# Routed rows kept in one DRAM region per expert, ranks by a segmented scan, row addresses from a table, and a new order of the first stage

### What does this kernel compute?

```python
xn = layernorm(x)
# s: a linear recurrence over time with a complex diagonal lam, then a small MLP and a layer norm
u = einsum('btd,edh->ebth', xn, W_in) + b_in            # in_r, in_i, o
h = scan over t of h[t] = lam * h[t-1] + gamma * (in_r + i in_i)[t]
out = h.real @ W_mid[0] + b_mid[0] - (h.imag @ W_mid[1] + b_mid[1]) + o
y = gelu(out @ w1_w + w1_b) @ w2_w + w2_b + out
s = layernorm(y) * ln_g + ln_b
# g: a mixture of experts, top one of 8 per token
one_hot = one_hot(argmax(xn @ Wg + bg), 8)
g = silu(einsum('etd,te->td', gelu(xn @ W1[e]) @ W2[e], one_hot))
return x + s * g
```

### What does the change do?

- The sorted array has a region of 8192 rows for each expert, and region 0 for dummy rows. A token's row is the number of its region times 8192 plus its rank in its expert. Only the 128 rows behind each expert's last row are written with dummy rows (eight small DMAs at addresses known after routing); the five filling DMAs ahead of routing and the wait for them are gone. The expert weights are laid out in the order of the regions.
- Ranks: a segmented scan over the one-hot array on VectorE and two accumulating matmuls take the place of the earlier matmuls, the counts, the paddings and the scan of bases.
- A table holds one row address per tile. SyncE reads it twice per tile (row address, expert from its upper bits), TensorE once per tile.
- The first stage is reordered: two tiles of each group are normalised on ScalarE and two on GpSimd, the rotated weights' cross products go from GpSimd to ScalarE, the reciprocal deviations come in other groups, the products of the blocks' weights are formed between the transposes, and there are 28 filler matmuls instead of 86.

The core of the diff (parts left out: the orders of ScalarE and VectorE that follow the same pattern, buffers and constants):

```diff
+    REGION = 8192
+    ACT_J = CH // 2
+    GROUPS = ((0, 1), (1, 3), (3, 6), (6, 8))
     SP_LOADS, ACT_LOADS = (0, 2, 4, 6), (1, 3, 5, 7)
     STD_AFTER = (1, 5, 9)
     PE_GROUPS, DVE_GROUPS = (0, 1, 2, 4, 5, 6), (3, 7)
-    WARM = 10
-    WARM_FIRST = 16
-    WARM_CARRY = 56
+    WARM = 4
+    WARM_FIRST = 24
...
-    xs_dram = nc.dram_tensor("sorted_rows", (NTILE * P, RW), F32, kind="Internal").ap()
+    xs_dram = nc.dram_tensor("sorted_rows", ((E + 1) * REGION, RW), F32, kind="Internal").ap()
...
+        def tile_row(eng, t):
+            return eng.value_load(addr[0:1, t:t + 1], min_val=0, max_val=E * REGION + NTOK)
+        def weights_of(row):
+            return ((row >> 13) & (E - 1)) * H
+        def wait_rstd(eng, bb):
+            g = [lo <= bb < hi for lo, hi in GROUPS].index(True)
+            if g:
+                eng.wait_ge(rstd_ready, g)
+            else:
+                eng.wait_ge(rstd0_ready, 1)
...
-            rounds = NTILE // RING
-            whole = rounds * RING * P
-            for u in range(RING):
-                sp.dma_start(xs_dram[0:whole, :].rearrange("(i u p) c -> u p i c", u=RING, p=P)[u],
-                             fill[:, u, :].unsqueeze(1).broadcast_to([P, rounds, RW])).then_inc(filled, 16)
-            sp.dma_start(xs_dram[whole:NTILE * P, :].rearrange("(u p) c -> p u c", p=P),
-                         fill[:, 0:NTILE - rounds * RING, :]).then_inc(filled, 16)
+            sp.dma_start(xs_dram[0:P, :], fill[:, :]).then_inc(pad_out, 16)
             sp.dma_start(down_w[:, :], down_dram).then_inc(down_in, 16)
-            def expert_weights(t, e):
+            sp.wait_ge(pad_at_ready, 1)
+            for i in range(E):
+                row = sp.value_load(pad_at[0:1, i:i + 1], min_val=REGION, max_val=E * REGION + NTOK)
+                sp.dma_start(xs_dram[bass.ds(row, P), :], fill[:, :]).then_inc(pad_out, 16)
+            def expert_weights(t):
                 if t >= URING:
                     sp.wait_ge(up_done, t - URING + 1)
-                sp.dma_start(up_t[:, t % URING, :], up_dram[:, bass.ds(e[t % 8], H)]).then_inc(upw_ld[t % URING], 16)
-            sp.wait_ge(tex_ready, 1)
-            e = experts(sp, 0)
+                sp.dma_start(up_t[:, t % URING, :], up_dram[:, bass.ds(weights_of(tile_row(sp, t)), H)]
+                             ).then_inc(upw_ld[t % URING], 16)
+            sp.wait_ge(addr_ready, 1)
             for t in range(URING):
-                expert_weights(t, e)
+                expert_weights(t)
+            sp.wait_ge(pad_out, 16 * (E + 1))
             sp.wait_ge(sorted_out, 16 * NT)
             sp.wait_ge(carry_ready, 4)
             for t in range(NTILE):
                 if t >= XRING:
                     sp.wait_ge(xsT_ready, t - XRING + 1)
-                sp.dma_start(xs_in[:, t % XRING, :], xs_dram[t * P:(t + 1) * P, :]).then_inc(xs_ld[t % XRING], 16)
+                sp.dma_start(xs_in[:, t % XRING, :], xs_dram[bass.ds(tile_row(sp, t), P), :]).then_inc(xs_ld[t % XRING], 16)
                 if t >= XRING:
-                    u = t - XRING + URING
-                    if u % 8 == 0:
-                        e = experts(sp, u // RING)
-                    expert_weights(u, e)
+                    expert_weights(t - XRING + URING)
             for u in range(NTILE - XRING + URING, NTILE):
-                if u % 8 == 0:
-                    e = experts(sp, u // RING)
-                expert_weights(u, e)
...
-            for bb in range(2):
-                n = slice(bb * CH, (bb + 1) * CH)
-                pool.wait_ge(stat_ready, bb + 1)
-                mark(G.tensor_scalar(std[:, n], mv[:, n, 1], EPS, None, ALU.add))
-                link(G.tensor_scalar(nmr[:, n], mv[:, n, 0], -1.0, None, ALU.mult))
-                link(G.tensor_tensor(rstd[:, n], std[:, n], neg_half[:], ALU.pow))
-                G.tensor_tensor(nmr[:, n], nmr[:, n], rstd[:, n], ALU.mult).then_inc(rstd0_ready, 1)
+            n = slice(0, CH)
+            pool.wait_ge(stat_ready, 1)
+            mark(G.tensor_scalar(std[:, n], mv[:, n, 1], EPS, None, ALU.add))
+            link(G.tensor_scalar(nmr[:, n], mv[:, n, 0], -1.0, None, ALU.mult))
+            link(G.tensor_tensor(rstd[:, n], std[:, n], neg_half[:], ALU.pow))
+            G.tensor_tensor(nmr[:, n], nmr[:, n], rstd[:, n], ALU.mult).then_inc(rstd0_ready, 1)
             def normalise(bb):
-                if bb >= 2:
-                    pool.wait_ge(rstd_ready, bb // 2)
+                wait_rstd(pool, bb)
                 for j in range(ACT_J, CH):
                     n = bb * CH + j
-                    last = G.tensor_scalar(xn[:, n, 0:D], x_sb[:, bb, j, :], mv[:, n, 0:1], rstd[:, n:n + 1],
-                                           ALU.subtract, ALU.mult)
+                    last = G.tensor_scalar(xn[:, n, 0:D], x_sb[:, bb, j, :], rstd[:, n:n + 1], nmr[:, n:n + 1],
+                                           ALU.mult, ALU.add)
...
+            normalise(0)
             pool.wait_ge(cs_ready, 1)
             link(G.tensor_scalar(pw[:, 1:3, 1, 1], pw[:, 1:3, 0, 1], mag[:, 0:1], None, ALU.mult))
             link(G.tensor_scalar(pw[:, 0, :, 1], pw[:, 2, :, 1], -1.0, None, ALU.mult))
             extend_pw(1)
-            normalise(0)
             extend_pw(2)
+            G.tensor_scalar(glam[:, :, :], pw[:, :, 1, :], pexp[:, 2:3], None, ALU.mult).then_inc(lam_ready, 1)
             normalise(1)
-            G.tensor_scalar(glam[:, :, :], pw[:, :, 1, :], pexp[:, 2:3], None, ALU.mult).then_inc(lam_ready, 1)
-            normalise(2)
-            pool.wait_ge(wT_ready, 1)
-            for l in range(1, CH):
-                G.tensor_scalar(tvp[:, l - 1, 0, :], wT[:, 1, :], pw[:, 2, 1, l:l + 1], None, ALU.mult)
-                last = G.tensor_scalar(tvp[:, l - 1, 1, :], wT[:, 1, :], pw[:, 1, 1, l:l + 1], None, ALU.mult)
-                if l == CH - 1:
-                    last.then_inc(tvp_ready, 1)
-                normalise(l + 2)
-            for bb in range(CH + 2, NB):
-                normalise(bb)
             pool.wait_ge(wmid_in, 16)
             G.tensor_scalar(gw[:, 0, :], wm[:, 0, :], pexp[:, 2:3], None, ALU.mult)
@@ -515,13 +509,25 @@
             mark(G.tensor_tensor(lamb[:, :, :], lamt[:, 0, :, :], lamt[:, 1, :, :], ALU.add))
             pool.wait_ge(pool_step, count[0])
             G.tensor_tensor(lamt[:, 0, :, 0:2], lamb[:, :, 0:2], lamb[:, :, 2:4], ALU.add).then_inc(gw_ready, 1)
+            normalise(2)
+            normalise(3)
+            normalise(4)
             pool.wait_ge(gw_ready, 1)
             mark(G.tensor_tensor(vbias[:, 0:2], lamt[:, 0, :, 0], lamt[:, 0, :, 1], ALU.add))
             link(G.tensor_copy(tab[:, :, 1], pw[:, :, 0, CH]))
-            n = 1
+            def extend_tab(n):
+                extend(tab, [tabt[:, i, :, 0:n + 1] for i in range(2)], n)
+            extend_tab(1)
+            normalise(5)
+            normalise(6)
+            extend_tab(2)
+            normalise(7)
+            n = 4
             while n < K:
-                extend(tab, [tabt[:, i, :, 0:n + 1] for i in range(2)], n)
+                extend_tab(n)
...
+            def cross_terms(l):
+                act.wait_ge(lam_ready, 1)
+                S.mul(tvp[:, l - 1, 0, :], wT[:, 1, :], pw[:, 2, 1, l:l + 1])
+                S.mul(tvp[:, l - 1, 1, :], wT[:, 1, :], pw[:, 1, 1, l:l + 1]).then_inc(tvp_ready, 1)
+            normalise(0)
+            deviation(1)
+            upper_x(0)
+            normalise(1)
+            act.wait_ge(wT_done, 1)
+            S.copy(wT[:, :, :], ps_wT[:, 0:2 * D]).then_inc(wT_ready, 1)
+            normalise(2)
+            act.wait_ge(wT_ready, 1)
+            cross_terms(1)
+            upper_x(1)
+            deviation(2)
+            cross_terms(2)
+            cross_terms(3)
+            normalise(3)
+            upper_x(2)
+            upper_x(3)
+            normalise(4)
+            normalise(5)
+            deviation(3)
+            upper_x(4)
             act.wait_ge(vT_done, 1)
             S.copy(v_h[:, 0, :, :], wi[:, 0:2, :])
             S.copy(v_h[:, 1:3, :, :], ps_vT[0][:, :])
             S.copy(v_h[:, 3, :, :], ps_vT[1][:, 0:2 * D]).then_inc(vH_ready, 1)
+            normalise(6)
+            upper_x(5)
+            normalise(7)
+            upper_x(6)
+            upper_x(7)
+            act.wait_ge(m0_ready, 1)
+            S.copy(m_h[:, 0, :], m_0)
+            S.copy(m_h[:, 1:CH, :], ps_m[:, D:CH * D]).then_inc(mH_ready, 1)
...
-            link(V.tensor_tensor(cand, cand, e_minus[:].unsqueeze(1).broadcast_to([P, NT, E]), ALU.mult))
-            link(V.tensor_reduce(pick[:], cand, AX_X, ALU.min))
-            V.tensor_tensor(onehot, pick[:].unsqueeze(1).broadcast_to([P, E, NT]),
-                            e_minus[:].unsqueeze(2).broadcast_to([P, E, NT]), ALU.is_equal).then_inc(onehot_ready, 1)
-            dve.wait_ge(m_done, 1)
-            V.tensor_tensor(m_0, ps_m[:, 0:D], wi[:, 2, :], ALU.add).then_inc(m0_ready, 1)
```

(203 more changed lines are left out.)

86 lines of the change are left out of this document (40 added, 46 removed).

### What did one profiled run look like?

How to read it: one execution, slowest core, us unless ns; L and a number is a source line. 1 busy time by engine, 2 the same in 40 slices (tenths; PEclk the granted TensorE clock), 3 DMA queues, 4 the chain that set the end, 5 groups by cost and what they waited for, 6 DMA issues and landing times.

```text
span 184.0 us, 3845 instructions
## 1 busy us (share of the span) xinstructions
PE 165.3 (90%) x1111; PEld 136.5 (74%) x1111; DVE 115.9 (63%) x425; ACT 82.2 (45%) x174; POOL 108.3 (59%) x175
## 2 busy tenths in 40 slices
PE   0188999999999999999999999999999999995691
PEld 0077999888743578654899999999999999961240
DVE  1978667899999994236666656565665656110760
ACT  3779975100074631548543544444454444510132
POOL 6789988268778778781048687745446454560000
PEclk9999999999999999999999999999999999999569
DMA  5999990001111112815386667767777754003968
GB/s 178 353 280 233 183 363 39 0 29 44 44 44 44 59 49 78 265 47 114 88 232 205 201 208 198 207 203 213 198 205 219 207 175 149 29 13 104 304 201 304
DMA packets 26276, 29.01 MB, mean 158 GB/s; under 512 B 3456, under 2 KB 17922, under 8 KB 26128
## 3 DMA queue, kind: packets, MB, share of 16 engines
q1 hardware_dynamic: 21584, 23.24, 45.9%
q0 software_dynamic: 2272, 4.27, 6.6%
q10 hardware_dynamic: 2400, 1.25, 2.5%
HBM read 19.75 MB, written 9.45 MB: 159 GB/s over the span
## 4 chain that ended last, share of the span: by engine, by line
PE 79%; POOL 6%; DMA 5%; issue 3%; DVE 3%; ACT 2%; POOLq 0%; SPq 0%; DVEq 0%
PE bank L1197 19%; PE bank L1210 18%; PE bank L1007 6%; PE bank L1009 6%; PE bank L1008 6%; PE bank L1236 4%; PE bank L1130 4%; PE bank L1123 3%; PE bank L1107 3%; DMA xn<-gate_rows 2%; PE bank L1186 2%; PE bank L1140 2%; PE bank L1025 2%; POOL xn L469 2%; PE bank L1024 2%
## 5 line engine op out<-in xcount | busy, mean ns | idle before, releaser
L554 POOL DMA_INDIRECT gate_rows<-rot,token x39 | 38.4, 985 | 37.5 <-DVE rot L946 31.6
L540 POOL DMA_INDIRECT sorted_rows<-xn,slot x32 | 33.8, 1055 | 13.9 <-issue 9.4
L1197 PE MATMUL bank<-xsT,up_t 128*128 128x128 f32 x312 | 41.3, 276 | 0.4 <-issue 0.3
L1210 PE MATMUL bank<-down_w,hT 128*128 x312 | 41.2, 275 | 0.2 <-issue 0.2
L1197 PEld LDWEIGHTS bank<-xsT,up_t 128*128 128x128 f32 x312 | 37.9, 192 | 0.9 <-DVE token L940 0.9
L1210 PEld LDWEIGHTS bank<-down_w,hT 128*128 128x128 f32 x312 | 37.9, 192 | 0.4 <-issue 0.4
L701 ACT ACTIVATE hT<-bank 128x512 f32<-128x512 f32 x39 | 23.3, 597 | 28.0 <-PE bank L1197 28.0
L946 DVE SCALAR_TENSOR_TENSOR rot<-th,bank 128x128 f32<-128x128 f32 x39 | 11.2, 287 | 30.1 <-ACT th L704 29.4
L643 ACT ACTIVATE blk<-bank,obias 128x512 f32<-128x512 f32 x8 | 5.5, 688 | 27.4 <-PE bank L1107 18.6
L704 ACT ACTIVATE th<-bank 128x128 f32<-128x128 f32 x39 | 10.8, 278 | 12.7 <-PE bank L1210 11.7
L916 DVE SCALAR_TENSOR_TENSOR s_sb<-s_sb,frstd,b_row 128x128 f32<-128x128 f32 x32 | 11.3, 352 | 1.1
(11 more groups left out here) (203 smaller groups left out, 323.3 us busy)
## 6 DMA issues: line engine op xcount, KB each, us to landing
up_t<-w_dram SPq DMA_DIRECT2D x39, 256.0 KB
xs_in<-sorted_rows SPq DMA_DIRECT2D x39, 66.0 KB, 3.2
sorted_rows<-fill SPq DMA_DIRECT2D x4, 594.0 KB, 10.6
x_sb<-x_dram SPq DMA_DIRECT2D x8, 256.0 KB, 3.8
down_w<-w_dram SPq DMA_DIRECT2D x1, 2048.0 KB, 13.3
out_dram<-x_sb SPq DMA_DIRECT2D x8, 256.0 KB, 2.3
xn<-gate_rows SPq DMA_DIRECT2D x4, 256.0 KB, 5.2
xn<-gate_rows ACTq DMA_DIRECT2D x4, 256.0 KB, 6.3
```

Source lines behind the costliest of these rows:

```text
L540: G.indirect_dma_start(out=xs_dram, out_offset=bass.IndirectOffsetOnAxis(ap=slot[:, n:n + 1], axis=0), in_=xn[:, n, :], in_offset=None).th ...
L554: G.indirect_dma_start(out=gate_dram, out_offset=bass.IndirectOffsetOnAxis(ap=token[:, t:t + 1], axis=0), in_=gate[:, t % GRING, :], in_of ...
L1197: last = mm(ps_up[t % 2][:, c * P:(c + 1) * P], up_t[:, t % URING, c * P:(c + 1) * P], xsT[:, t % 2, :], start=True, stop=True)
L1210: last = mm(dst, hT[:, t % RING, c * P:(c + 1) * P], down_w[:, bass.ds(e + c * D, D)], start=(c == 0), stop=(c == HC - 1))
```

### How fast was the old version?

| | |
|---|---|
| time, median of 3 runs | 187.32 us (186.43 to 187.91) |
| profiled execution, its own time | 185.68 us |
| its span | 184.0 us |
| PE busy | 165.3 us, 90% of the span, x1111 |
| DVE busy | 115.9 us, 63%, x425 |
| ACT busy | 82.2 us, 45%, x174 |
| POOL busy | 108.3 us, 59%, x175 |
| chain of waits, by engine | PE 79%, POOL 6%, DMA 5%, issue 3%, DVE 3%, ACT 2% |

### What did the forecast say?

TensorE was taken to bound the kernel almost throughout. Later logits (1.4 us) against shorter routing put the carried products about 0.8 us earlier; the sum, 0.8 to 2 us less, gave 185.8 us, range 181.5 to 189.0 us.

### Did it help?

Run time went up by 8.5%.

| | before | after |
|---|---|---|
| time, median of 10 runs each | 187.33 us (186.16 to 189.27) | 205.19 us (201.99 to 212.98) |
| ratio, 95% interval | | 1.0849 (1.0796 to 1.0903) |
| profiled execution | 185.68 us, span 184.0 us | 207.59 us, span 205.8 us |

The change made the kernel slower by 8.5%, about 16 us.

The account below looks back on a forecast made before the run.

Parts of the forecast that it names:

- the strongest way to a slower kernel: Expert stage, SyncE: two address reads per tile at 0.95 us each, 2.67 us against 1.9 us, about 210 us; slower: chance 0.21.
- The 39 tiles stay bound by TensorE: Expert stage: its 39 tiles of 1.9 us each would stay bound by TensorE.
- GpSimd's term: First stage: sixteen tiles normalised instead of eight at 0.82 us each, adding 6.6 us; tables at about 34 us.
- The logits' term: First stage: last group normalised only at about 27.5 us, logits ending near 30.5 us, 1.4 us later than before.
- fewer fillers: Early on, TensorE: fewer filler matmuls could cost clock; covered by the upper end of the range, 189.0 us.
- Routing became shorter: Routing on VectorE: counts, paddings and bases leave, about 2.5 us, against a 0.7 us scan; rotation near 37.0 us.
- the removed fill of the DRAM array: Filling DMAs ahead of routing: they overlapped other work, so no gain was counted for removing them.

### Why the kernel became slower, and why the prediction missed it

The prediction was 185.8 us, in a range of 181.5 to 189.0 us, from a first stage about 1 us shorter and an expert stage that TensorE goes on bounding. The measured times are 187.33 us before and 205.19 us after, with a ratio of 1.0849 (1.0796 to 1.0903), about 16 us.

- **The main cause.** SyncE reads the row address table twice per tile, for the row load and for the weight load, and each read brings a range test with it. That takes SyncE 2.35 us per tile, where TensorE needs 1.89 us, so SyncE became the limit of the expert stage, which lengthened from 72.6 to 91.4 us in the profiled executions; 0.46 us more for each of 31 tiles (the first eight are loaded ahead) makes 14 us. With one read per tile in place of two, and all else as in the changed kernel, the time fell to 190.3 us (1.0137 of the kernel before, 1.0061 to 1.0213); with both reads kept but without range tests, on SyncE and on TensorE, to 188.76 us (1.0029, 0.9979 to 1.0079). The reads put alone into the kernel before took it to 207.97 us (1.1068). So the second read with its test is needed for the loss, and the two reads suffice for it.
- **The step that failed.** The prediction named this as the strongest way to a slower kernel, with 2.67 us per tile and about 210 us, and then set it aside. It took the 0.95 us by which one row load of the kernel before was longer than the others (1.37 us against 0.42 us) for the price of reading the packed word, held the word's eight extractions to be part of it, and charged less than half: at most 0.77 us of issues and 0.95 us of reads, 1.72 us, which is 0.2 us under TensorE's pace. The mis-sized term is SyncE's work between the issues, 1.67 us instead of at most 0.95 us. A read with its range test takes 0.57 us, if it costs the same ahead of both loads, and the two of them 1.14 us; the rest of the gaps, put down to the addresses, is 0.34 us ahead of a weight load and 0.19 us ahead of a row load. The sum had no term for the addresses, although the 0.34 us stood in the trace before as the gap between a row load and a weight load without a wait. With two issues of 0.34 us that makes the 2.35 us.
- **The price came from a row without a read.** The kernel before reads its word between a row load and a weight load, in every eighth tile, and the long row load is not next to such a place. Where the word was read, the gap was 0.91 us with eight values formed from it, as in the changed kernel with one. So the extractions, for which the price was halved, showed no price there. That the full price, 2.67 us, would have come nearer is luck. Why that one row load took longer stays open.
- **"The 39 tiles stay bound by TensorE" fell with it.** Before, SyncE waited 23.6 us in 30 times for TensorE's up products; after, 3.0 us in 10 times. That wait was the whole reserve, about 0.8 us per tile, and the two reads alone take 1.14 us. The Trainium skill, Perfetto Trace Analysis, section What "DMA-bound" means, describes a limit at the issuing engine's sequencer as a track that is solid with DMA slices. The trace here differs: SyncE was the limit with slices of 0.68 us in 2.35 us, since reads, tests and arithmetic lie in the gaps. The measurement decides.
- **GpSimd's term was mis-sized.** The prediction charged the eight more tiles that GpSimd normalises with 0.82 us each, and had its tables ready at about 34 us. The rewritten operation takes a median of 0.45 us per tile (0.805 us before), sixteen keep GpSimd busy for 7.6 us where eight did for 6.9 us, and the tables were ready at 31.25 us.
- **The logits' term missed the other way.** They were forecast for 30.5 us; VectorE could start on them at 33.63 us in the profiled execution, in which the granted clock was 0.50 from 12 to 22 us and mostly again from 28 to 39 us, where it is given as 1.00 before. The prediction gave fewer fillers a place only in the upper end of its range. That few fillers can cost the clock is shown: in the kernel before, the cut from 86 to 28 fillers alone brought it to 0.50 from 18 to 37 us and the time to 193.68 us (1.0362, 1.0309 to 1.0416). That the clock alone made the logits late in the new order is not shown: with 94 fillers, at the full pace from about 22 us on, VectorE started at 33.63 us too, behind three fillings of 0.6 us each. The Trainium skill, TensorE: Matmul & The Clock Gate, section What's actually happening, says that the array is throttled by default and that activity releases it; the trace of the kernel before agrees, where ten fillers took 1.24 us at 12.73 us and 0.72 us at 14.24 us.
- **What the new order is worth is not separated from the clock.** With the same 28 fillers the carried products start at 57.13 us in the old order and at 52.92 us in the new one (changed kernel with one read), about 4 us earlier, but still later than the 49.63 us of the old order with 86. The clock was low in different stretches of the two, though: 0.50 from 18 to 37 us in the old order, 0.53 from 12 to 22 us and 0.69 from 28 to 39 us in the new one. The new order with 94 fillers and one read took 190.8 us (188.01 to 192.17) against 190.3 us (188.85 to 191.55), which settles no difference. An arrangement that holds the clock and keeps the fillers off the chain was not tried.
- **What was right.** Routing became shorter. From the logits to the rotation it was forecast to take 6.5 us instead of 8.7 us; it took 8.0 us in the profiled execution after, part of it at the lower clock, and 6.1 us with 94 fillers, at the full clock. That the removed fill of the DRAM array would give nothing was not tested alone; without the range tests, and with the fill gone, the time is that of the kernel before.
- **What stays open.** Without the range tests the whole time is within a percent of before, although the profiled execution of that run reached the expert stage at 91.54 us, 3.4 us later than before. Runs of that kernel had mean clocks from 0.93 to 0.98, so the first stage's loss seems to differ from one execution to the next; how much of it an average execution has was not measured.

### What carries over to other kernels?

A queue's own engine has a budget per tile: add up the issues and every register read, range test and address computation of a loop turn, and hold the sum against the pace of the engine that it feeds, with the wait it now has as the only reserve. The timeline shows such work as gaps without a wait, so an issue engine whose rows fill a third of the time can be the bottleneck. Read a value once per turn and keep it in a register, or pack several into one word, and price a read from a place where the program really makes one, by the whole difference to the same place without it: here a long row that held no read gave the price, and the gaps that showed it were not looked at. The granted clock of a window is to be held against the durations of equal instructions in it. Filler matmuls that look idle may be what holds TensorE's clock; taking them out is a change of its own and is to be timed alone.

### What did the runs show of the hardware that was not expected?

- A read of a table value by SyncE took 0.57 us, of which the range test behind the load (a fused comparison and an assertion) is 0.27 to 0.28 us. The rest of the gap, put down to the address, was 0.34 us for the weights and 0.19 us for the rows. Eight values formed from a packed word showed no cost over one (a gap of 0.91 us either way).
- GpSimd's normalisation of a 128x128 f32 tile, as multiply and add with two column operands, took a median of 0.45 us; as subtract and multiply, it took 0.805 us. Why was not tried.
- TensorE was busy without a break from 28 to 39 us in the changed kernel, and its granted clock was still 0.54 in that window.
- The granted clock of the profile read 1.00 at the start of the changed kernel with one read and 94 fillers, while TensorE ran at its lower pace: four transposes took 1.09 us at 12.01 us and 0.61 us at 22.81 us.
